# Half of the first image's attention weights turned by VectorE and DMAs instead of TensorE, with new instruction orders

**Trace summary.** The page is one execution under the profiler, slowest core; times in us unless marked ns, Lnnn a source line. Parts: engine busy times, 40 slices in busy tenths (PEclk is TensorE's granted clock), DMA queues, the critical chain, the costliest instruction groups (busy, mean ns, idle before and its releaser), DMA issues.

```text
span 344.5 us, 6292 instructions; the slowest of 8 cores (339.4 to 344.5 us)
## 1 busy us (share of the span) xinstructions
PE 330.0 (96%) x2310; PEld 300.5 (87%) x2310; DVE 233.4 (68%) x615; ACT 169.9 (49%) x311; POOL 57.9 (17%) x56
## 2 busy tenths in 40 slices
PE   5999999899999999999999999999999999979986
PEld 5788998788999999888989999789999999869775
DVE  5756589996997986956654785737252627888625
ACT  2476743265774615236865314276855646324320
POOL 2003000450024310022060010050300100250050
PEclk9999999999999999999999999999999999989999
DMA  3830104556644154091144534291100000740192
GB/s 99 192 95 0 65 7 121 128 136 156 149 98 98 43 131 104 20 197 32 25 123 98 125 95 93 65 162 23 61 3 2 0 2 4 149 97 1 33 244 95
DMA packets 27631, 29.03 MB, mean 84 GB/s; under 512 B 7184, under 2 KB 20944, under 8 KB 27600
## 3 DMA queue, kind: packets, MB, share of 16 engines
q1 hardware_dynamic: 22912, 24.10, 29.0%
q10 hardware_dynamic: 4688, 4.53, 6.4%
HBM read 13.80 MB, written 2.23 MB: 47 GB/s over the span
## 4 chain that ended last, share of the span: by engine, by line
PE 76%; DVE 15%; issue 4%; DMA 2%; ACT 1%; POOL 0%; SPq 0%; DVEq 0%; POOLq 0%
PE total L1046 16%; PE total L984 11%; PE total L1102 7%; PE slot L880 4%; PE slot L886 4%; PE slot L889 4%; PE slot L887 4%; PE slot L882 4%; PE slot L881 4%; PE slot L1034 3%; PE slot L1026 3%; PE slot L1027 3%; PE slot L1030 3%; DVE normed L1667 2%; PE slot L995 2%
## 5 line engine op out<-in xcount | busy, mean ns | idle before, releaser
L984 PEld LDWEIGHTS total<-e0T,imageT 128*128 128x128 f32 x512 | 59.1, 192 | 4.2 <-DMA e0T<-blocks 2.1
L984 PE MATMUL total<-e0T,imageT 128*128 128x128 f32 x512 | 60.8, 276 | 1.9 <-DMA e0T<-blocks 1.9
L1046 PE MATMUL total<-x,e 128*128 128x128 f32 x512 | 60.9, 275 | 0.0
L1046 PEld LDWEIGHTS total<-x,e 128*128 128x128 f32 x512 | 59.7, 192 | 0.8
L609 ACT ACTIVATE e<-slot,negmax 128x1024 f32<-128x1024 f32 x32 | 35.7, 1115 | 29.5 <-DVE negmax L1438 27.1
L1438 DVE TENSOR_REDUCE negmax<-slot 128x1 f32<-128x1024 f32 x32 | 38.7, 1218 | 13.9 <-PE slot L889 13.0
L666 ACT ACTIVATE silu<-slot 128x512 f32<-128x512 f32 x32 | 19.0, 597 | 35.0 <-PE slot L882 32.6
L1102 PE MATMUL total<-routed_down,e0T 128*128 128x128 f32 x256 | 33.1, 282 | 1.0 <-POOL e0T L483 1.0
L1102 PEld LDWEIGHTS total<-routed_down,e0T 128*128 128x128 f32 x256 | 32.0, 198 | 1.9 <-POOL e0T L483 1.2
L483 POOL TENSOR_TENSOR e0T<-e0T 128x512 f32<-128x512 f32 x16 | 20.3, 1290 | 78.2 <-DMA e0T<-combine_scratch 78.2
L1446 DVE STREAM_TRANSPOSE blocks<-e 128x1024 f32<-128x1024 f32 x24 | 29.4, 1233 | 4.7 <-DMA e0T<-blocks 4.3
(11 more groups left out here) (211 smaller groups left out, 604.6 us busy)
## 6 DMA issues: line engine op xcount, KB each, us to landing
e0T<-blocks SPq DMA_DIRECT2D x160, 64.0 KB, 2.0
e0T<-combine_scratch SPq DMA_DIRECT2D x24, 256.0 KB, 7.6
image<-in_x SPq DMA_DIRECT2D x8, 256.0 KB, 4.3
imageT<-in_x_tokens SPq DMA_DIRECT2D x4, 512.0 KB, 5.3
e0T<-blocks ACTq DMA_DIRECT2D x32, 64.0 KB, 2.2
out<-tokens SPq DMA_DIRECT2D x8, 256.0 KB, 2.2
e0T<-combine_scratch ACTq DMA_DIRECT2D x8, 256.0 KB, 8.0
e<-in_L_ffn_W_gate SPq DMA_DIRECT2D x1, 256.0 KB, 6.3
```

Of the source, the lines that this page charges most:

```text
L984: last = eng.matmul(total[k][:, tile(j)].rearrange("p (a j) -> p a j", a=QUADS), imageT[n % 2][:, m, :], exps[:, m], start=(m == 0), stop= ...
L1046: last = eng.matmul(total[k][:, tile(j)], e1[:, t, tile(i)], x1[n % 2][:, t, :], start=(t == 0 and j == 0), stop=(t == T - 1 and j == TK - ...
```

**Timings so far.**

| | before |
|---|---|
| time, median of 3 runs | 347.65 us (346.95 to 347.74) |
| profiled execution: its own time | 346.17 us |
| its span, slowest core | 344.5 us |
| spans of the 8 cores | 339.4 to 344.5 us |
| TensorE matmul (PE) busy | 330.0 us, 96% of the span |
| VectorE (DVE) busy | 233.4 us, 68% |
| ScalarE (ACT) busy | 169.9 us, 49% |
| GpSimd (POOL) busy | 57.9 us, 17% |
| chain that ended last | PE 76%, DVE 15%, issue 4%, DMA 2% |

**Reference program.**

```python
# x: (32, 128, 32, 32) f32
h = group_norm(x, gn_w, gn_b).reshape(B, C, H * W)
qkv = einsum('oc,bcn->bon', qkv_w, h) + qkv_b[None, :, None]
q, k, v = split(qkv, 3, axis=1)
attn = softmax(einsum('bcn,bcm->bnm', q, k) * C ** -0.5, axis=-1)
h = einsum('bcm,bnm->bcn', v, attn)
x = x + (einsum('oc,bcn->bon', proj_w, h) + proj_b[None, :, None]).reshape(x.shape)
t = to_tokens(x)
xt = ln(t)
xn = xt / (norm(xt, axis=-1, keepdims=True) + 1e-12)
t = t + einsum('bij,bjd->bid', softmax(einsum('bid,bjd->bij', xn, xn) ** 2, axis=-1), xt)
xf = ln(t)
shared = (silu(xf @ shared_gate) * (xf @ shared_up)) @ shared_down
routed = the sum over the top 2 of 8 experts e of probs[e] * ((silu(xf @ W_gate[e]) * (xf @ W_up[e])) @ W_down[e])
x = from_tokens(t + shared + routed)
```

**Modification.** For the first image, tiles 0 to 3 are still turned by TensorE. Tiles 4 to 7 (pairs 2 and 3) go the way of the other images: `transpose_blocks(0, 4)` to `(0, 7)` on VectorE, and `move_blocks(0, 2, ...)` and `(0, 3, ...)`, all 8 calls in the sync engine's list. The pairs' numbers shift by two (`moved`), the waits of `exp0` and `attend` follow, and four turns of TensorE and four copies of ScalarE are gone. The order of steps changes in every engine's list, also for the later images: steps are swapped with near neighbours. The new order of `USES` follows TensorE's. The core of the diff:

```diff
@@ -31,29 +31,29 @@
 FIRST_PARTS = [(0, slice(0, 2 * P), slice(0, 2 * P)), (1, slice(0, CHUNK), slice(2 * P, 6 * P)),
                (0, slice(2 * P, CHUNK), slice(6 * P, N))]
 MIRRORED = [0, 0, 2, 2, 4, 4, 6, 6]
+TURNED = 2
 USES = [
...
-    ("shift", 0), (("turned", 3), 0), ("groups", 1), (("scores", 4), 0), (("scores", 5), 0), (("scores", 6), 0),
-    (("turned", 4), 0), (("scores", 7), 0), (("turned", 5), 0), ("query", 1), (("turned", 6), 0), ("shift", 1),
-    (("turned", 7), 0), (("scores", 0), 1), (("scores", 1), 1), (("scores", 2), 1), (("scores", 3), 1),
-    ("attended", 0), (("scores", 4), 1), (("scores", 5), 1), ("groups", 2), (("scores", 6), 1), (("scores", 7), 1),
-    ("cosine", 0), ("query", 2), (("gram", 0), 0), (("scores", 0), 2), ("shift", 2), (("scores", 1), 2),
-    (("scores", 2), 2), (("gram", 1), 0), (("scores", 3), 2), (("scores", 4), 2), (("gram", 2), 0), ("attended", 1),
...
+    ("shift", 0), (("turned", 3), 0), (("scores", 4), 0), ("groups", 1), (("scores", 5), 0), (("scores", 6), 0),
+    (("scores", 7), 0), ("query", 1), ("shift", 1), (("scores", 0), 1), (("scores", 1), 1), (("scores", 2), 1),
+    (("scores", 3), 1), ("attended", 0), (("scores", 4), 1), (("scores", 5), 1), ("groups", 2), (("scores", 6), 1),
+    (("scores", 7), 1), ("cosine", 0), ("query", 2), (("gram", 0), 0), ("shift", 2), (("scores", 0), 2),
...
@@ -288,7 +288,7 @@
             return slice(t * P, (t + 1) * P)
 
         def moved(n, r):
-            return PAIRS * (n - 1) + r
+            return PAIRS * n + r - TURNED
 
         def whole(slot):
             return slots[slot][:, :, :].rearrange("p k n -> p (k n)")
...
@@ -366,7 +366,8 @@
             def move_blocks(n, r, a):
                 pair = moved(n, r)
                 eng.wait_ge(blocks_done, 2 * pair + 2)
-                eng.wait_ge(total_filled[r // 2], SUM_PLACE["attended", n - 1] + 1)
+                if n > 0:
+                    eng.wait_ge(total_filled[r // 2], SUM_PLACE["attended", n - 1] + 1)
                 if n > 2:
                     for k in range(K):
                         if r < 2:
...
@@ -381,36 +382,46 @@
             load_group()
             load_image(1)
             load_tokens(0)
+            load_tokens(1)
             load_experts()
-            load_tokens(1)
+            move_blocks(0, 2, 1)
+            move_blocks(0, 2, 0)
+            move_blocks(0, 2, 3)
+            move_blocks(0, 2, 2)
             load_image(2)
+            move_blocks(0, 3, 1)
+            move_blocks(0, 3, 3)
+            move_blocks(0, 3, 2)
+            move_blocks(0, 3, 0)
             move_blocks(1, 0, 0)
+            move_blocks(1, 0, 3)
             move_blocks(1, 0, 1)
-            move_blocks(1, 0, 3)
             move_blocks(1, 1, 2)
+            move_blocks(1, 1, 0)
             move_blocks(1, 1, 1)
-            move_blocks(1, 1, 0)
+            move_blocks(1, 2, 0)
             move_blocks(1, 2, 2)
             move_blocks(1, 2, 3)
-            move_blocks(1, 2, 0)
+            move_blocks(1, 3, 2)
+            move_blocks(1, 3, 0)
+            move_blocks(1, 3, 3)
             load_image(3)
...
@@ -598,14 +609,11 @@
             def exp0(n, t):
                 slot, before = place(n, "scores", t)
                 eng.wait_ge(max_done, n * T + t + 1)
-                if n == 0 and t > 1:
+                if n == 0 and 1 < t < 2 * TURNED + 2:
                     turned, turns = place(0, "turned", t - 2)
                     eng.wait_ge(slot_filled[turned], turns + 1)
-                if n == 1 and t < 2:
-                    turned, turns = place(0, "turned", T - 2 + t)
-                    eng.wait_ge(slot_filled[turned], turns + 1)
-                if (n - 1) * T + t > 1:
-                    eng.wait_ge(blocks_done, (n - 1) * T + t - 1)
+                if n * T + t > 2 * TURNED + 1:
+                    eng.wait_ge(blocks_done, n * T + t - 2 * TURNED - 1)
                 eng.activation(e0[:, t % 2, :], whole(slot), ACT.Exp, bias=negmax[:, t:t + 1],
                                accum_out=den[:, t:t + 1]).then_inc(slot_read[slot], 1)
 
...
@@ -730,41 +739,41 @@
             first_image_hi(1)
             read_folded_queries()
             first_fold_hi()
+            first_query_hi(0)
+            first_query_hi(1)
             folded_queries_hi()
-            first_query_hi(0)
             scale_values(0)
-            first_query_hi(1)
             first_query_hi(2)
             for i in range(0, 3):
                 exp0(0, i)
             read_turned(0)
+            read_turned(1)
             exp0(0, 3)
-            for i in range(1, 4):
-                read_turned(i)
-            for i in range(4, 7):
-                exp0(0, i)
-            read_turned(4)
+            read_turned(2)
+            read_turned(3)
+            exp0(0, 4)
+            exp0(0, 5)
             h_high(1, 0, 1)
             scale_values(1)
-            read_turned(5)
+            exp0(0, 6)
+            query_hi(1)
             exp0(0, 7)
-            query_hi(1)
-            read_turned(6)
+            exp0(1, 0)
+            exp0(1, 1)
             read_attended(0, 0)
...
@@ -972,7 +981,7 @@
                     eng.wait_ge(tokens_loaded[n % 2], 16 * (n // 2 + 1))
                 if j == 0 and SUM_PLACE["attended", n] > 0:
                     eng.wait_ge(total_read[k], SUM_PLACE["attended", n])
-                if n == 0:
+                if n == 0 and t < 2 * TURNED:
                     turned, before = place(0, "turned", t)
                     eng.wait_ge(slot_read[turned], before + 1)
                     exps = e0T[:, t * N:(t + 1) * N].rearrange("p (m a j) -> p m a j", m=T, a=QUADS)
...
@@ -1131,35 +1140,31 @@
             attend(0, 0)
             project_shift(0)
             turn_weights(3)
+            scores(0, 4)
             group_means(1)
-            for i in range(4, 7):
-                scores(0, i)
-            turn_weights(4)
+            scores(0, 5)
             attend(0, 1)
+            scores(0, 6)
             scores(0, 7)
-            turn_weights(5)
             attend(0, 2)
+            attend(0, 3)
             queries(1)
-            turn_weights(6)
-            attend(0, 3)
             project_shift(1)
-            turn_weights(7)
-            for i in range(0, 3):
+            for i in range(0, 4):
                 scores(1, i)
             attend(0, 4)
-            scores(1, 3)
             attend(0, 5)
             project_attended(0, 0)
+            scores(1, 4)
+            scores(1, 5)
             attend(0, 6)
             attend(0, 7)
-            scores(1, 4)
             project_attended(0, 1)
-            scores(1, 5)
             attend(1, 0)
-            attend(1, 1)
             group_means(2)
             scores(1, 6)
             scores(1, 7)
+            attend(1, 1)
             attend(1, 2)
             turn_cosine(0, 0)
             turn_cosine(0, 1)
...
@@ -1754,100 +1755,105 @@
             read_folded_values()
             first_query_lo(0)
             first_query_lo(1)
-            channel_half(1, 0)
             row_max(0, 0)
             first_query_lo(2)
             row_max(0, 1)
             row_max(0, 2)
+            channel_half(1, 0)
             channel_half(1, 1)
             row_max(0, 3)
+            divide(0, 0)
             channel_sums(1)
-            clear_mirror_sums()
             read_shift(0)
-            divide(0, 0)
             group_variance(1)
-            for i in range(4, 7):
-                row_max(0, i)
+            row_max(0, 4)
+            row_max(0, 5)
+            transpose_blocks(0, 4)
+            folded_queries_lo()
             group_scale(1)
-            folded_queries_lo()
+            transpose_blocks(0, 5)
             group_shift(1)
             h_exact(1)
+            h_lo_half(1, 0)
+            row_max(0, 6)
+            h_lo_half(1, 1)
             row_max(0, 7)
-            h_lo_half(1, 0)
-            h_lo_half(1, 1)
+            transpose_blocks(0, 6)
             query_lo(1)
             read_shift(1)
-            channel_half(2, 0)
+            clear_mirror_sums()
             row_max(1, 0)
+            transpose_blocks(0, 7)
             row_max(1, 1)
             transpose_blocks(1, 0)
             row_max(1, 2)
+            channel_half(2, 0)
+            row_max(1, 3)
             transpose_blocks(1, 1)
+            add_attended(0, 0)
+            channel_half(2, 1)
+            divide(0, 1)
             transpose_blocks(1, 2)
-            row_max(1, 3)
-            divide(0, 1)
+            transpose_blocks(1, 3)
+            channel_sums(2)
+            row_max(1, 4)
+            ln1_stats_half(0, 0)
             split_weight(0)
-            add_attended(0, 0)
-            ln1_stats_half(0, 0)
-            channel_half(2, 1)
...
```

More of the change, by code:

```diff
@@ L46 @@
[L46 to L50, removed]
@@ new lines @@
+    (("scores", 1), 2), (("scores", 2), 2), (("gram", 1), 0), (("scores", 3), 2), (("scores", 4), 2),
```

(116 more changed lines are left out.)

156 lines of the change are left out of this document (73 added, 83 removed).

**After the run.** Change in run time: +2.0%.

| | before | changed |
|---|---|---|
| time, median of 4 runs each | 347.69 us (346.95 to 348.15) | 353.80 us (353.57 to 355.24) |
| ratio to before, 95% interval | | 1.0203 [1.0174, 1.0231] |
| profiled execution: its own time | 346.17 us | 355.24 us |
| its span, slowest core | 344.5 us | 353.5 us |
| first image's `turn_cosine(0, 0)` starts, mean of 8 cores | 70.3 us | 77.6 us |

The last two rows come from the timelines of all eight cores. Of the 8.1 us by which the profiled executions differ on the mean core, 7.3 us are there at 78 us, and 0.8 us is added behind it. The medians differ by 6.1 us; the profiled execution of the changed kernel was the longest of its four.

What follows compares the result with a forecast made beforehand. From 20 us on TensorE was taken to bound the kernel, with the sync queue as the change's cost: 347.65 + 1.8 (lateness) - 0.4 (new later orders) = 349.0 us, range 345.0 to 351.2.

Steps and rivals of the forecast that it cites:

- The turns removed, 3.5 us, become waiting: TensorE before the second image's scores: four turns of 0.87 us each go, 3.5 us in all, which turns into waiting.
- The sync queue is the cost: Sync queue: 32 added DMA issues of 0.585 us plus about 0.04 us between them, 20 us.
- When the queue begins the second image's issues: Sync queue: last pair's issues run to about 53.5 us; the second image's begin there instead of 49.91, 3.6 us later.
- the step that failed: Sync queue: second image's issues begin 3.6 us later, yet 36 of them end at 76.0 us instead of 74.5.
- What the queue regains behind that: Second image's first 36 issues: 24.61 us before, some of it waits; at 0.625 us each they take 22.5.
- the 1.8 us that it gave for attend(1,4): TensorE, second image: attend(1,4) starts near 78 us instead of 76.2, about 1.8 us late, and the lateness stays.
- the sum: Whole kernel: 347.65 + 1.8 - 0.4 = 349.0 us, from attend(1,4)'s lateness and the later orders' return.
- The later orders give back 0.4 us: Behind 78 us, where TensorE is nearly full: the new orders later return perhaps 0.4 us.
- VectorE's 4.9 us fit in: VectorE: four added transposes of 1.24 us, 4.9 us, most of it fitting into its idle time before 45 us.

**Why the prediction was right in direction and wrong in size.**

The forecast was 349.0 us, in a range of 345.0 to 351.2; the kernel took 353.8 us (before 347.7). The main cause of the loss is the sync engine's queue: the 32 DMAs that move the first image's last four tiles stand in it, one issue behind the other, ahead of the second image's 48, so these begin at 56.5 us instead of 50.3 on the mean core, TensorE waits for blocks that have not been issued yet, and the 3.5 us of turns taken from it become waits. The loss is there when the turn of the first image's cosine tokens begins: on the mean core at 77.6 us, in the kernel before at 70.3. Two runs show the queue's part. With all bytes kept and half of these 32 issues moved to GpSimd's queue, this turn began at 72.8 us. With 24 of the 32 left out it began at 72.9 us, and the kernel's ratio to the one before fell from 1.0203 [1.0174, 1.0231] to 1.0115 [1.0065, 1.0166]. A third run places the loss: the moved tiles alone, with the old orders behind attend(1,2), had all 7.3 us of lateness at that point and a ratio of 1.0168 [1.0119, 1.0218].

A second, smaller cause is VectorE: it has the second image's first pair of tiles ready 2.2 us later than before, and this shows as soon as the queue is eased.

Point by point:

- **The turns removed, 3.5 us, become waiting: right.** TensorE's busy time rose from 330.0 to 330.8 us with 32 matmuls fewer, its idle time from 14.5 to 22.7 us, and the gap ahead of the second image's scores, foreseen as the place that the turns had filled, was 2.3 us.
- **The sync queue is the cost: right as the larger part.** It went from less than 1% to 7% of the chain. The trace agrees with the Trainium skill, "DMA: Bandwidth & Descriptors", section "Issuing engines are not separate DMA queues", by which other engines' queues share the same DMA engines and save only issue time: here issue time was what was short, and half of the issues on GpSimd brought the first image's cosine turn 4.8 us forward.
- **When the queue begins the second image's issues: forecast 3.6 us late, measured 6.2.** This is the first half of the step that failed. Forecast was 53.5 us, read is 56.06 on the slowest core. The first 16 issues took 11.5 us instead of 10, as one of them took 1.8 us; the image load behind them ended at 45.2 us; the last pair's transpose, which stood behind the second image's first row maximum, ended at 45.7 us; and the next 16 issues took 10.3 us.
- **What the queue regains behind that: forecast 2.1 us, measured nothing.** This is the second half. The forecast took some of the 24.6 us, in which the kernel before made the second image's first 36 issues, for waits, and put 22.5 us in their place. The trace of the kernel before has them one right behind the other, with one of 2.0 us among them, and in the changed kernel they took 25.1 us. So the 36 ended at 81.2 us and not at 76.0, which is 6.7 us later than before and not 1.5. The forecast did not name attend(1,2), which waits for the 24th of these issues, but by its own figures that would have come some 1.7 us late (53.5 us, 15.0 us for 24 issues, and the 1.5 us from there as in the kernel before), much like the 1.8 us that it gave for attend(1,4). It came 6.7 us late (75.05 against 68.32), and attend(1,4) 8.0 us late (84.22 against 76.20). So the path was right, and the queue's lateness on it was put too small by a factor of four.
- **The granted clock was not in the sum.** Behind waits of about 2 us and more the clock fell from 2.4 to 1.2 GHz on some cores, in stretches where it had been 1.00 before. Where this lay on the path it cost time: attend(1,2) took 3.53 us instead of 2.05 on the slowest core, and the same happened on four of the eight cores, 0.5 us on their mean. Filling the waits with matmuls whose result nobody reads sped up the second image's first scores from 7.15 to 5.69 us, yet the kernel became no faster (ratio 1.0246 [1.0185, 1.0307]); but there the matmuls filled in ahead of attend(1,2) ended 1.8 us after its blocks had landed, so this does not measure the clock. With 24 issues left out, filling the first gap alone brought the mean core from 346.1 to 344.7 us and the median from 352.1 to 349.5, the latter with overlapping intervals. What the clock costs in all in the changed kernel stays open.
- **The later orders give back 0.4 us: not borne out.** With all tiles turned by TensorE, the later orders alone made the kernel slower, ratio 1.0073 [1.0044, 1.0102], and 2.1 us longer behind the cosine turn. In the changed kernel, the ratio with them is 1.0203 and without them 1.0168, with overlapping intervals, so neither a gain nor a loss is shown there.
- **VectorE's 4.9 us fit in: wrong, though the queue hid it.** The second image's first row maximum began no later than before (43.7 us on the mean core, before 44.3), but the transposes of its first pair ended at 52.4 instead of 50.3 us: the last transpose of the first image, a half of the third image's statistics and one more row maximum stand ahead of them. In the changed kernel the queue came to this pair 4.1 us later still. In the two runs that eased the queue, by leaving issues out or by giving half to GpSimd, it issued the pair within 0.03 us of the transpose, at 52.7 us, and the cosine turn stayed 2.5 us behind that of the kernel before. That this rest is VectorE's is read from the traces; no run took the transposes away and left the rest.

What stays open: with half of the issues on GpSimd, the cosine turn came 4.8 us earlier on the mean core and the end 3.4 us (349.8 to 346.4 us), but the time of the slowest core only went from a ratio of 1.0203 to 1.0167, with overlapping intervals. The slowest of eight cores varies more from one execution to the next than their mean does, and why it gained less was not settled.

**What to carry to other kernels.**

Count DMA issues per queue as one counts matmuls: 32 issues of 0.6 us are 20 us of a serial engine, whatever the bytes and however idle the DMA engines. Take the queue's pace from a stretch of the trace as it is (24.6 us for 36 issues, here) and not from the shortest issue: what looks like waits in it may be slow issues, and it will not be regained. When work is moved off the busiest engine, look for the second limit behind the one that was found: here the transposes were late too, and showed only when the queue was eased. Matmuls that fill a wait must end before what is waited for comes, or they become the delay. Orders that were tuned around one bottleneck are to be timed on their own when the bottleneck is moved.

**What the runs showed of the hardware that was not expected.**

- A gap of 2.3 us in a TensorE that had been nearly full was followed by matmuls at 1.2 GHz on all eight cores of the changed kernel; the gaps of up to 1.3 us in the kernel before left the clock at 1.00. Filled down to 0.3 us with matmuls whose result nobody reads, the gap left the clock at 1.00 on all eight. The length of a gap did not decide alone: of seven cores that waited 2.1 to 3.0 us ahead of attend(1,2), four fell to 1.2 GHz and three did not. By the Trainium skill, "TensorE: Matmul & The Clock Gate", section "HAM oscillation — how this bites in real kernels", a wait for DMAs between bursts of matmuls can bring the engine back cold. The trace agrees for the waits for blocks on the slowest core (2.39 and 2.66 us, a granted clock of 0.88 and 0.83 in the windows from 50 and 70 us, before 1.00); the gap of 2.3 us was a wait for VectorE.
- A 64 KB DMA between SBUF partitions cost 0.585 to 0.60 us to issue on the sync engine and 0.54 us on GpSimd, and the two queues ran side by side. Single issues on the sync engine took up to 2.0 us, in the kernel before as in the changed one.
- An fp32 matmul of 128x128 by 128 columns took 0.23 us as a filler, twice the 0.11 us of a transpose of the same size.
- Clearing 128x4096 fp32 on GpSimd took 3.5 us (from 10.50 us on), and three small VectorE steps that began meanwhile took 3.0 to 3.3 us instead of 0.15 to 0.29: they ended when the clearing did.
